# Ten chunks instead of eight in a similarity stage, the root taken in the widening copy, no zero products, new orders

## What was changed

The first 32 rows come in eight chunks (2, 2, 2, 2, 4, 4, 8, 8) instead of six (2, 2, 4, 4, 4, 16), the rest in two chunks of 16 as before. The inverse is taken of the squared norm, with the floor squared too, and the root is taken by ScalarE in the widening copy, so that the step root is gone. Every idleN step is gone from TensorE's order, warm21 stays. All four orders are new, and a fourth marker tile (rows8) is made among the constants.

```diff
--- before.py
+++ after.py
@@ -24,7 +24,7 @@
 
 
 
-CHUNKS = [2, 2, 4, 4, 4, 16, 16, 16]
+CHUNKS = [2, 2, 2, 2, 4, 4, 8, 8, 16, 16]
 RING_ROWS = 32
 FIRST_ROW = [sum(CHUNKS[:k]) for k in range(len(CHUNKS) + 1)]
 FIRST_PAIR = [r // 2 for r in FIRST_ROW]
@@ -42,25 +42,25 @@
 
 
 
-SIM_TENSOR = ("warm21 idle4 reduce0 idle4 ml0 reduce1 expand0 ml1 ml2 ml3 expand1 reduce2 gram0 expand2 reduce3 gram1 idle2 "
-              "reduce4 idle2 expand3 gram2 expand4 gram3 gram4 gram5 idle2 reduce5 idle7 expand5 gram6 gram7 gram8 gram9 gram10 gram11 gram12 "
-              "reduce6 gram13 expand6 gram14 gram15 gram16 gram17 gram18 gram19 reduce7 gram20 expand7 gram21 "
-              "gram22 gram23 gram24 gram25 gram26 gram27 gram28 gram29")
-SIM_SCALAR = ("square0 square1 wl0 wl1 root0 widen0 wl2 wl3 root1 square2 widen1 mlhi0 mlhi1 mlhi2 mlhi3 square3 "
-              "root2 hi1 widen2 square4 root3 hi2 hi3 square5.0 widen3 root4 square5.1 widen4 hi4 square5.2 hi5 "
-              "square5.3 hi6 square6.0 root5 widen5 hi7 hi8 hi9 square6.1 square6.2 hi10 hi11 hi12 square6.3 "
-              "square7.0 hi13 hi14 root6 hi15 widen6 square7.1 hi16 hi17 square7.2 hi18 square7.3 hi19 hi20 root7 "
-              "hi21 widen7 hi22 oh0 oh1 hi23 hi24 oh2 hi25 hi26 vh0 oh3 hi27 hi28 hi29 hi30 vh1 gh0 gh1 vh2 gh2 "
-              "exps hi31 gh3 vh3")
-SIM_VECTOR = ("one0 one1 wlow0 wlow1 invert0 scale0 wlow2 wlow3 invert1 two2 one2 scale1 invert2 two3 lo1 one3 scale2 scale3 "
-              "two4 one4 invert3 lo2 invert4 lo3 scale4 scale5 lo4 scale6 add5.2 lo5 add5.3 two5 one5 lo6 invert5 scale7 scale8 lo7 scale9 lo8 lo9 scale10 scale11 scale12 scale13 lo10 scale14 lo11 add6.2 lo12 "
-              "add6.3 two6 one6 lo13 scale15 invert6 lo14 lo15 scale16 scale17 scale18 lo16 scale19 lo17 add7.2 "
-              "lo18 lo19 add7.3 scale20 two7 one7 lo20 scale21 scale22 invert7 lo21 scale23 lo22 scale24 scale25 "
-              "lo23 lo24 scale26 lo25 ol0 ol1 scale27 scale28 lo26 lo27 scale29 ol2 lo28 scale30 lo29 scale31 lo30 "
-              "lo31 gates ol3")
+SIM_TENSOR = ("warm21 reduce0 reduce1 ml0 expand0 ml1 expand1 ml2 reduce2 ml3 expand2 reduce3 gram0 expand3 reduce4 "
+              "gram1 reduce5 expand4 gram2 expand5 gram3 gram4 reduce6 gram5 expand6 gram6 gram7 reduce7 gram8 gram9 "
+              "gram10 expand7 gram11 reduce8 gram12 expand8 gram13 gram14 gram15 gram16 gram17 gram18 reduce9 gram19 "
+              "gram20 expand9 gram21 gram22 gram23 gram24 gram25 gram26 gram27 gram28 gram29")
+SIM_SCALAR = ("square0 square1 wl0 widen0 wl1 wl2 wl3 widen1 square2 square3 mlhi0 widen2 mlhi1 mlhi2 square4 mlhi3 "
+              "hi1 hi2 widen3 square5 square6.0 hi3 widen4 square6.1 widen5 hi4 square7.0 square7.1 hi5 hi6 hi7 widen6 "
+              "square8.0 square8.1 hi8 hi9 square8.2 hi10 square8.3 widen7 hi11 square9.0 hi12 hi13 widen8 hi14 "
+              "square9.1 hi15 hi16 hi17 square9.2 hi18 square9.3 hi19 hi20 exps hi21 hi22 widen9 vh0 oh0 oh1 oh2 hi23 "
+              "hi24 hi25 gh0 gh1 hi26 oh3 hi27 gh2 vh1 vh2 hi28 hi29 gh3 vh3 hi30 hi31")
+SIM_VECTOR = ("one0 one1 wlow0 invert0 wlow1 wlow2 invert1 scale0 wlow3 one2 scale1 invert2 one3 scale2 invert3 two4 "
+              "one4 lo1 lo2 scale3 two5 invert4 one5 lo3 invert5 scale4 add6.1 lo4 scale5 two6 scale6 one6 lo5 scale7 "
+              "invert6 lo6 add7.1 lo7 two7 scale8 one7 scale9 lo8 scale10 scale11 lo9 invert7 lo10 add8.2 lo11 add8.3 "
+              "two8 scale12 scale13 one8 lo12 lo13 scale14 invert8 scale15 lo14 scale16 lo15 scale17 lo16 lo17 scale18 "
+              "add9.2 scale19 lo18 add9.3 scale20 two9 one9 lo19 lo20 scale21 scale22 lo21 invert9 scale23 ol0 lo22 "
+              "lo23 scale24 scale25 lo24 scale26 ol1 scale27 lo25 scale28 lo26 scale29 lo27 ol2 lo28 scale30 lo29 lo30 "
+              "ol3 scale31 lo31 gates")
 SUMMED_BY_TENSOR = ()
-SIM_POOL = ("row5.1.0 row5.1.1 row5.1.2 row5.1.3 row6.1.0 row6.1.1 row6.1.2 row6.1.3 row7.1.0 row7.1.1 row7.1.2 "
-            "row7.1.3 vl0 vl1 gl0 gl1 vl2 vl3 mls0 gl2 mls1 mls2 gl3 mls3")
+SIM_POOL = ("mls0 row8.1.0 mls1 row8.1.1 mls2 row8.1.2 row8.1.3 row9.1.0 row9.1.1 row9.1.2 row9.1.3 vl0 gl0 vl1 gl1 "
+            "vl2 gl2 vl3 gl3 mls3")
 
 
 
@@ -197,7 +197,6 @@
     at("xn_hi", xn_hi, [P, PAIR_SLOTS, 2, N], F32R)
     at("xn_lo", xn_lo, [P, PAIR_SLOTS, 2, N], F32R)
     at("inv_wide", wide, [P, 2, NT, P])
-    at("root", wide + 4096, [P, 2, NT, max(CHUNKS)])
     at("inv", wide + 4608, [P, 2, NT, max(CHUNKS)])
     at("ml_hi", ml, [P, NT, N], F32R)
     at("ml_lo", ml + FOUR, [P, NT, N], F32R)
@@ -314,7 +313,7 @@
 
 
     x_ring, sq, xn, xn_hi, xn_lo = (c[n] for n in ("x_ring", "sq", "xn", "xn_hi", "xn_lo"))
-    root, inv, inv_wide = c["root"], c["inv"], c["inv_wide"]
+    inv, inv_wide = c["inv"], c["inv_wide"]
     filled, small_in, scaled, reduced = (shared[n] for n in ("filled", "small_in", "scaled", "reduced"))
     hi_ready, lo_ready, grams_done, tile_done = (shared[n] for n in ("hi_ready", "lo_ready", "grams_done", "tile_done"))
     ml_split = shared["ml_split"]
@@ -323,7 +322,7 @@
     l_in = [sem(f"l_in{t}") for t in range(NT)]
     v_in, o_in, g_in, cleared, zeroed = sem("v_in"), sem("o_in"), sem("g_in"), sem("cleared"), sem("zeroed")
     squared, added_here, added_pool = sem("squared"), sem("added_here"), sem("added_pool")
-    rooted, inverted, widened, expanded = sem("rooted1"), sem("inverted"), sem("widened"), sem("expanded")
+    inverted, widened, expanded = sem("inverted"), sem("widened"), sem("expanded")
     l_high, l_low, ml_done, ml_high = sem("l_high"), sem("l_low"), sem("ml_done"), sem("ml_high")
     ml_taken = sem("ml_taken")
     v_high, o_high, g_high = sem("v_high"), sem("o_high"), sem("g_high")
@@ -419,20 +418,13 @@
             nc.scalar.activation(sq[:, q % SQ_SLOTS, 0:rows, :], x_ring[:, at:at + rows, :], ACT.Square
                                  ).then_inc(squared, 1)
 
-        def take_root(k):
-            act.wait_ge(reduced, k + 1)
-            if k >= 2:
-                act.wait_ge(inverted, 2 * k - 3)
-            nc.scalar.activation(root[:, k % 2, :, 0:CHUNKS[k]], norm_bank(k)[:, 0:NT * CHUNKS[k]].rearrange(
-                "p (t b) -> p t b", t=NT), ACT.Sqrt).then_inc(rooted, 1)
-
         def widen(k):
             rows = CHUNKS[k]
             act.wait_ge(inverted, 2 * k + 2)
             if k >= 2:
                 act.wait_ge(expanded, k - 1)
             nc.scalar.activation(inv_wide[:, k % 2, :, :].rearrange("p t (b m) -> p t b m", b=rows),
-                                 inv[:, k % 2, :, 0:rows, None].to_broadcast([P, NT, rows, P // rows]), ACT.Copy
+                                 inv[:, k % 2, :, 0:rows, None].to_broadcast([P, NT, rows, P // rows]), ACT.Sqrt
                                  ).then_inc(widened, 1)
 
         def hi(u):
@@ -478,7 +470,7 @@
 
         act.wait_ge(filled, 1)
         nc.scalar.activation(c["root_idle"][:], c["eps"][:], ACT.Sqrt)
-        run(SIM_SCALAR, {"square": square, "root": take_root, "widen": widen, "wl": l_part, "mlhi": ml_part, "vh": v_part,
+        run(SIM_SCALAR, {"square": square, "widen": widen, "wl": l_part, "mlhi": ml_part, "vh": v_part,
                          "oh": o_part, "gh": g_part, "exps": exponentials, "hi": hi})
 
     @block.gpsimd
@@ -534,12 +526,13 @@
 
         def invert(k):
             rows = CHUNKS[k]
-            dve.wait_ge(rooted, k + 1)
+            dve.wait_ge(reduced, k + 1)
             if k >= 2:
                 dve.wait_ge(widened, k - 1)
-            nc.vector.reciprocal(inv[:, k % 2, :, 0:rows], root[:, k % 2, :, 0:rows]).then_inc(inverted, 1)
+            nc.vector.reciprocal(inv[:, k % 2, :, 0:rows], norm_bank(k)[:, 0:NT * rows].rearrange(
+                "p (t b) -> p t b", t=NT)).then_inc(inverted, 1)
             dve.wait_ge(inverted, 2 * k + 1)
-            nc.vector.tensor_scalar(inv[:, k % 2, :, 0:rows], inv[:, k % 2, :, 0:rows], 1.0 / NORM_EPS, None, ALU.min
+            nc.vector.tensor_scalar(inv[:, k % 2, :, 0:rows], inv[:, k % 2, :, 0:rows], NORM_EPS ** -2, None, ALU.min
                                     ).then_inc(inverted, 1)
 
         def scale(u):
```

## What the kernel has to compute

```python
x = normal (64, 128, 512) f32          # B, L, N
xn = jnp.transpose(x, (2, 0, 1))       # N, B, L
x_norm = xn / jnp.maximum(jnp.linalg.norm(xn, axis=-1, keepdims=True), 1e-12)
mean_sim = jnp.einsum('nbl,mbl->nm', x_norm, x_norm) / B       # 512 x 512 over all 64 rows b
# 153 largest of each row (without itself) -> graph An; out = An @ (x adj) + bias
x = layernorm(x + out)
# then a gated mix of a cosine graph and a Gaussian graph (W_lang, W_grav, W_V, W_O), layernorm
```

## Baseline

| what | value |
|---|---|
| median of 3 runs | 296.28 us (294.35 to 296.61) |
| profiled execution: its own time; span of its slowest core | not listed apart from the runs above; 277.2 us (cores 274.9 to 277.2) |
| busy over the span: TensorE, VectorE, ScalarE, GpSimd | 96%, 77%, 57%, 23% |
| similarity stage | up to about 139 us |
| VectorE busy, 60 to 120 us, per 10 us | 9.89, 9.73, 9.98, 9.89, 9.79, 10.00 us |
| granted TensorE clock, per 10 us from 40 us on | 0.84, 0.87, 0.85, 0.87, 0.95, 0.81, 0.95, 1.00 |
| Gram products, total busy (L659, L666, L663) | 94.9, 71.4, 17.8 us, overlapping in the pipeline |

### One profiled run, no edit

The page is one execution under the profiler, slowest core; times in us unless marked ns, Lnnn a source line. Parts: engine busy times, 40 slices in busy tenths (PEclk is TensorE's granted clock), DMA queues, the critical chain, the costliest instruction groups (busy, mean ns, idle before and its releaser), DMA issues.

```text
span 277.2 us, 4071 instructions; the slowest of 8 cores (274.9 to 277.2 us)
## 1 busy us (share of the span) xinstructions
PE 266.7 (96%) x1490; PEld 226.1 (82%) x1490; DVE 214.8 (77%) x367; ACT 157.2 (57%) x258; POOL 63.2 (23%) x78
## 2 busy tenths in 40 slices
PE   8999998999999999999999999999999999999990
PEld 3789785788988898888878999887888988988670
DVE  0367979899999999992889986098977274787883
ACT  3568993498078136549279844017366334828574
POOL 4000080052035000208945564000000200302310
PEclk9999998898899889999999999999999999999997
DMA  6999995379027513050000000023000000000134
GB/s 168 265 318 286 339 346 174 81 225 267 36 85 252 205 14 140 1 141 13 0 1 1 2 2 2 0 59 93 4 0 0 2 0 1 2 0 0 40 115 151
DMA packets 10246, 26.56 MB, mean 96 GB/s; under 512 B 1392, under 2 KB 1520, under 8 KB 10224
## 3 DMA queue, kind: packets, MB, share of 16 engines
q1 hardware_dynamic: 10224, 26.29, 30.6%
HBM read 24.18 MB, written 2.10 MB: 95 GB/s over the span
## 4 chain that ended last, share of the span: by engine, by line
PE 78%; DVE 13%; ACT 3%; issue 2%; POOL 2%; ACTq 0%; DVEq 0%
PE bank L659 19%; PE bank L666 9%; PE bank L820 7%; PE bank L1276 6%; PE bank L1274 6%; PE bank L1275 6%; PE bank L614 3%; PE bank L600 3%; PE bank L810 3%; PE bank L663 2%; DVE stats L1612 2%; POOL sq L490 2%; PE bank L637 2%; DVE sq L520 2%; PE bank L605 1%
## 5 line engine op out<-in xcount | busy, mean ns | idle before, releaser
L659 PE MATMUL bank<-xn_lo,xn_hi 128*128 128x512 f32 x248 | 94.9, 413 | 1.2 <-DVE xn_lo L560 1.2
L666 PE MATMUL bank<-xn_hi 128*128 128x256 f32 x248 | 71.4, 288 | 0.0
L659 PEld LDWEIGHTS bank<-xn_lo,xn_hi 128*128 128x128 f32 x248 | 49.3, 199 | 9.6 <-DVE xn_lo L560 1.9
L666 PEld LDWEIGHTS bank<-xn_hi 128*128 128x128 f32 x248 | 49.5, 200 | 2.6
L443 ACT ACTIVATE xn_hi<-xn 128x1024 fp32r<-128x1024 f32 x31 | 32.5, 1054 | 20.5 <-DVE xn L554 14.2
L560 DVE TENSOR_TENSOR xn_lo<-xn,xn_hi 128x1024 fp32r<-128x1024 f32 x31 | 39.8, 1293 | 5.4 <-ACT xn_hi L443 5.4
L554 DVE TENSOR_TENSOR xn<-x_ring,bank 128x1024 f32<-128x1024 f32 x32 | 38.1, 1215 | 5.3 <-PE bank L645 5.1
L419 ACT ACTIVATE sq<-x_ring 128x2048 f32<-128x2048 f32 (+1 forms) x17 | 30.5, 1804 | 6.2 <-DMA x_ring<-in_x 6.2
L490 POOL TENSOR_TENSOR sq<-sq 128x512 f32<-128x512 f32 x12 | 17.2, 1463 | 65.0 <-ACT sq L419 65.0
L663 PE MATMUL bank<-xn_hi 128*128 128x256 f32 x62 | 17.8, 288 | 0.0
L1637 DVE TENSOR_TENSOR t_lo<-bank,t_hi 128x512 fp32r<-128x512 f32 x16 | 10.6, 681 | 7.1 <-ACT t_hi L1430 7.1
(11 more groups left out here) (257 smaller groups left out, 632.6 us busy)
## 6 DMA issues: line engine op xcount, KB each, us to landing
x_ring<-in_x SPq DMA_DIRECT2D x32, 512.0 KB, 11.0
x_sb<-in_x_own SPq DMA_DIRECT2D x8, 256.0 KB, 6.6
out<-raw_o SPq DMA_DIRECT2D x8, 256.0 KB, 2.1
raw_l<-in_L_gnn_W_lang SPq DMA_DIRECT2D x4, 256.0 KB, 7.3
raw_v<-in_L_gnn_W_V SPq DMA_DIRECT2D x1, 1024.0 KB, 9.4
raw_o<-in_L_gnn_W_O SPq DMA_DIRECT2D x1, 1024.0 KB, 12.9
raw_g<-in_L_gnn_W_grav SPq DMA_DIRECT2D x1, 1024.0 KB, 6.4
x_next<-in_x_own SPq DMA_DIRECT2D x4, 256.0 KB, 3.5
```

What stands on the lines that cost most here:

```text
L659: nc.tensor.matmul(banks[t][:], left, xn_lo[:, s, j, :], start=first and (t > 0 or DIRECT == 0), stop=last_row and t > 0, skip_group_check ...
L666: return nc.tensor.matmul(hh(banks, t).rearrange("p (m n) -> p m n", n=P), left, blocks[:, a:b + 1:b - a, :], start=False, stop=last_row, ...
```

## Forecast, written ahead of the run

TensorE was taken to set the pace, with VectorE nearly as full (also called the true limit). 6.2 us removed less 2.8 us added leaves 3.4, less 1 is 2.4 us: 296.28 to 293.9 us, 8 in 10 between 290.3 and 297.5 us.

## On the chip

The kernel now needs 2.7% less time.

| | before | after |
|---|---|---|
| median | 296.29 us (294.35 to 296.61, 4 runs) | 286.38 us (285.55 to 289.64, 4 runs) |
| ratio after to before, 95% interval | | 0.9727 [0.9683, 0.9771] |
| slowest core's span in the profiled execution | 277.2 us | 284.7 us |
| mean granted clock of its cores | 0.962 to 0.974 | 0.970 to 0.983 |

The kernel is 2.7% faster by this ratio, which is estimated from fast runs and is not the quotient of the two medians (they lie 9.9 us or 3.3% apart). And yet its profiled span is longer, by 7.5 us. After, an execution lasts 2.0 us longer than the span of its slowest core (286.68 against 284.7 us). Before, 296.3 us stand against a span of 277.2 us: 19 us that no instruction of that profile fills. The profiled execution of before was not like the timed ones.

What follows compares the result with a forecast made beforehand.

Steps and rivals of the forecast that it cites:

- The sum of the schedule: Similarity stage: 6.2 us at most removed, 2.8 us added, about 3.4 us left at best, less 1 us lost: 2.4 us gain.
- 5.0 us of zero products: TensorE's path: the 21 zero products of the idle steps go, about 5.0 us in all; they mostly filled waits, which shrink too.
- a wait of 1.2 us: TensorE's 1.22 us wait for xn_lo at 44 us should go, as the new chunks there have two pieces each.
- 2.8 us of new reductions and expansions: On TensorE, two more chunks, each with a reduction (0.96 us) and an expansion (0.44 us): +2.8 us.
- 1 us for new waits: Another 1 us of gain lost to TensorE's waits, a late ml copy near the first Gram, and the root's move.
- The one at the first 16-row reduction: TensorE wants the reduction for rows 32 to 47 one Gram product earlier, so stands 1 to 2 us; last add 70 to 71.5 us.
- all later stages pass the gain on: Behind the similarity stage, the later stages should pass on the 2.4 us gain.
- VectorE's adds: VectorE gets about 1.4 us more adding: two large adds of 2.29 us for rows 16 to 31 stay, small ones after them twice.
- the way to the other side: TensorE idles in early waits, its clock falls in ml or first Gram products: near 299 us; slower by over 1%: 0.17.
- The root: The root leaves ScalarE and a step leaves the chain from norm to scale; hidden after the first chunks.

## Looking back

### Why the prediction was wrong

**The main cause of the gain.** In ordinary executions of the kernel before, TensorE was held at 0.81 of its clock for a long stretch on most cores (163 to 164 us on six of eight cores of a traced one), and in its four executions the changed kernel was not held on any core. A core is called held here where its mean granted clock is below 0.93, else free. Of 272 core executions of before 234 were held, with a median span of 292.2 us; the 38 free ones took 275.9 us. Of 32 of the changed kernel none was held; they took 281.6 us. Counted by core, 16.3 us are thus won by the hold that is gone, and 5.7 us are lost by the new chunks and orders. One execution of before shows both sides in the same code: held cores 291.4 to 292.5 us, the best free core 274.7 us. For the slowest core of an execution, which sets the time, the medians are 292.8 us before and 284.4 us after, 8.4 us less, and the measured ratio of 0.9727 is 8.1 us of 296.3 us.

Chance of the chip is not what makes the difference. Four variants of the changed kernel, each with one small edit, ran on the same four chips as before: 12 of their 128 core executions were held, against 248 of 288 of before. For the executions from which the median of 296.29 us comes, the cores were not recorded. But of the 36 executions of before with a record, each of the 35 with held cores took 292.2 us or more, and the one with none took 279.08 us, less than any of the changed kernel.

**The step that failed first: the profile was taken for the timed executions, and the clock that the change gives back was put at nothing.** The prediction subtracted a sum made on one trace (slowest span 277.2 us, short stretches at 0.81) from the median of others (296.28 us). The 19 us between the two were in plain sight and were not asked about. Other executions have about 2 us there: with slowest spans of 292.5 and 292.6 us, two of before took 294.55 and 294.59 us. The gain came out of those 19 us. The forecast range of 290.3 to 297.5 us had no place for it, and the measured 286.38 us lies below.

**The sum of the schedule had the wrong sign.** Forecast was a gain of 2.4 us in the similarity stage: 5.0 us of zero products and a wait of 1.2 us gone, 2.8 us of new reductions and expansions, 1 us for new waits. Free core against free core (the fastest of either kernel) it is a loss of 4.8 us: the transposes behind the last Gram product start at 139.3 us instead of 134.5 us. The wait of 1.22 us near 44 us went as forecast. The waits of TensorE for VectorE were the term that was mis-sized: with the wait that goes and the new ones they were to come out about even, and they grew by 4.5 us, from 3.8 to 8.3 us. The one at the first 16-row reduction is 3.1 us (forecast 1 to 2 us): the squares were added by 69.4 us, even before the 70 to 71.5 us of the forecast, but TensorE stood there from 66.3 us on. And a second of 3.1 us stands before the last Gram products, which the prediction did not have: it forecast that all later stages pass the gain on. With both waits TensorE was granted the lower of its two levels, 1.2 GHz, for 3.4 us, so each cost more than it lasted; the sum had put this at nothing. Half of the two stretches is another 3.4 us. With these two terms the sum is 4.5 + 3.4 + 2.8 - 5.0 = 5.7 us of loss, an estimate near the 4.8 us measured. The same price shows where one reduction of before was moved ahead by one Gram product: with a wait of 2.2 us free cores were 4.3 us slower.

The second of these waits has a cause that the prediction did not count: where GpSimd worked at the same time, VectorE's subtractions took up to 2.3 us instead of 1.2 us, and 1.8 us instead of 0.7 us. Five of them, about 5 us more in all, stand just ahead of the last Gram products in the changed kernel, where in the new orders GpSimd splits the weights with hardly a pause. VectorE's adds grew by 1.4 us as forecast, its whole work by 5.2 us (215.1 to 220.3 us). No run took this part by itself.

**The zero products.** The forecast that they mostly filled waits was right, and the way to the other side that it named, a clock that falls in the early waits, did happen, in part: on three of eight cores of the profiled execution the clock fell to half near 12 us for 3.4 to 6.8 us, in the products of W_lang. The stretches of one of them (busy us of PE, PEld, DVE, ACT, POOL, clock, DMA share, GB/s):

```profile
10.00:20.00 10.00, 8.73 (x43) 8.06 (x43) 5.00 (x10) 5.34 (x8) 0.00 (x0) 0.66 1.01 319
```

43 matmuls got through where a core without the fall has 72 in the same 10 us. Over all traces, this early fall came to 20 of 40 cores in the kernels without zero products around the first reduction and to 3 of 48 in those with them. In before, with the zero products taken out alone, the kernel was slower, by 0.6 to 2.2% (300.43 against 294.64 us). With 21 of them put back into the waits of the changed kernel it took 284.51 us, and its free cores 280.2 us instead of 281.6 us. They were worth keeping, and their absence is part of the 5.7 us.

**The root.** Forecast as hidden, and right: with it alone moved, the kernel before took 292.02 us beside 292.26 us, and its free cores 275.5 us beside 275.9 us.

**What the hold is, and what stays open.** The Trainium skill, page "TensorE: Matmul & The Clock Gate", Part 1, tells of a peak-current limiter that takes a die to 13/16 of the clock once three of its cores run dense matmuls, and holds it while the load lasts. The level agrees with the 0.8125 of the clock records here. Three points do not: with the root alone moved, cores 0 and 1 of a die were held (289.0 and 289.5 us) beside cores 2 and 3, free (274.4 and 276.4 us, clock 0.994 and 0.991); the changed kernel keeps all eight cores on dense products from 18 to 68 us (47.4 us of these 50 busy on core 0) and is not held; and on held core 3 of before the stretch ended at 222 us, though TensorE was busy for all of the time from 200 to 220 us and from 222 to 242 us. The page also says that operands of zeros do not trip it; the runs fit that, as taking the zero products out left 30 of 32 cores held and putting them into the waits of the changed kernel left 30 of 32 free. That it is a current at all, no run here can show.

Which part of the chunks and orders sets the kernel free was not isolated. Ruled out as the switch, each alone: the zero products, the root, a pause of TensorE near 70 us (put into before, 20 of 32 cores were held; filled with real products in the changed kernel, 0 of 32), and GpSimd's adds of chunk 5 (with these on VectorE 78 of 80 cores were held, from the same 57 to 59 us on as in before). The new chunks with the old orders as far as they fit, or the new orders with the old chunks, were not run. What leans one way: with 24 zero products put around two early reductions of the changed kernel, 6 of 32 cores were held, and with four more adds on GpSimd 4 of 32, against none; its even load from 12 us on may be what keeps it free. This is argued, not shown, and rests on two of four executions each; most cores stayed free in both.

### What to carry to other kernels

Compare the profiled execution's span and clock with those of the timed executions before summing anything on its rows; a gap of 19 us between time and span is a finding, not an overhead. On eight cores read the clock and span of every core of every execution: medians of held and of free cores, taken apart, tell what an order costs and what the clock costs, where the total mixes them. A reordering that loses 5.7 us on a free core can still win 8 us in all, and its next version should be judged on both counts.

### What the runs showed of the hardware

- TensorE's granted clock has a long stretch at 0.81, of 159 to 164 us in every held core that was traced unbroken, which outlasted the load it began in by several stages: begun at 57 us in the Gram products, it still ran at 220 us. A wait of 2.2 us with a half clock behind it interrupted the stretch; it came back 3.4 to 6.8 us later and ended 158 to 160 us after its first start, as if it had not been interrupted. It is not the only form: the first profile of before has stretches at 0.81 of 3.3 to 15.1 us, and a few cores had a mean clock of 0.81 over their whole span (three executions of 306 to 308 us).
- It comes to cores in pairs (0 and 1, 2 and 3, and so on) in every execution recorded, not always to a whole die, and its share differs from chip to chip: 26 of 56 cores of before on one, 102 of 104 on another. The traces of one chip had it begin at 36 to 37 us, those of two others at 56 to 59 us, in orders that are nearly the same up to that point.
- A subtraction of 128x1024 on VectorE took 1.2 us with GpSimd idle and up to 2.4 us where GpSimd worked at the same time; one of 128x512 took 0.7 and up to 1.8 us.
